# Bias by TensorE and relu on ScalarE in the node pass of a two-layer graph network

### What is the reference?

```python
x = _layernorm(x + _L0_gnn_ref(x, edge_attr_512, ...), axis=-1)   # 64 segment products per edge, summed by dst
# second layer, on x1 = the x above
agg = segment_sum(x[src], dst)
indeg = segment_sum(ones, dst)
h = where(indeg[:, None] > 0, agg, x)
h = einsum('nd,od->no', h, W) + b
h = relu(h)
mean = mean(h, axis=0); var = var(h, axis=0)
h = (h - mean) * rsqrt(var + BN_EPS) * gamma + beta
out = _layernorm(x + h, axis=-1)
```

### What does the change do?

In the node pass TensorE adds b to z by a product of a row of ones with b in three bfloat16 parts. ScalarE reads the result twice: once as a masked relu into a buffer of two, once as a copy without relu into the kept rows. VectorE computes x1 from its own statistics (ScalarE did so before) and adds both h and its squares (GpSimd added the squares before). x is loaded eight tiles ahead, into the rows where z will lie, and x1 goes to a ring of four. Since z now holds b, a sum over several edges holds it too often; a column `repeats`, worked out in the first groups of the path products from two sets of small products, counts the surplus, and the edge pass subtracts b times that count. The relu of the residual pass is joined to its scaling.

```diff
 # GpSimd, node pass
-                if exists(i, j - 3):
-                    n, slot, use, rows = tile(i, j - 3)
-                    add_squares(n, (j - 3) % 2, rows)
+            for n in range(NT):
+                _, slot, use, rows = tile(0, n, M)
+                pool.wait_ge(x_loaded[slot], 16 * use + 16)
+                gather(zcols(n)[0:rows], sum0, node_row, n, rows, x_patched[slot],
+                       bounds_check=ET * P - 1, oob_is_err=False)
 # TensorE
+            for t in range(ET):
+                mm = pe.matmul(p_misc[:, t:t + 1], same16[:, t, :], notfirst[:, t:t + 1], start=True, stop=True)
+            mm.then_inc(S["counts_psum"], 1)
...
+                    pe.matmul(p_z[k][0:rows, :], ones3n[:, 0:rows], b3, start=True, stop=False)
                     pe.wait_ge(S["x1_lo_ready"], n + 1)
 # ScalarE, node pass
+                    act.activation(hms[j % 2][0:rows, :], p_z[j % 2][0:rows, :], ACT.Relu, scale=col(noedge, n)[0:rows]
+                                   ).then_inc(S["hm_ready"], 1)
+                    act.copy(zcols(n)[0:rows], p_z[j % 2][0:rows, :]).then_inc(S["z_ready"], 1)
...
-                    act.activation(ring[0:rows, slot, :], ring[0:rows, slot, :], ACT.Identity, scale=col(rstd, slot)[0:rows],
-                                   bias=col(nmr, slot)[0:rows]).then_inc(S["x1_ready"], 1)
...
+                    act.wait_ge(S["hm_ready"], n + 1)
...
+                    squares(n, j % 2, hms[j % 2], rows)
+                if exists(i, j + 3):
+                    standard_deviation(*tile(i, j + 3, M), 0)
 # VectorE, node pass
-                    dve.tensor_tensor(zcols(n)[0:rows], zcols(n)[0:rows], negb[0:rows], ALU.max).then_inc(S["h_ready"], 1)
...
+                    dve.tensor_scalar(ring[0:rows, slot % 4, :], zcols(n)[0:rows], col(mv, 2 * (slot % X))[0:rows],
+                                      col(rstd, slot % X)[0:rows], ALU.subtract, ALU.mult).then_inc(S["x1_ready"], 1)
...
+                    dve.tensor_tensor(acc[0:rows, 1, :], acc[0:rows, 1, :], sq[0:rows, j % 2, :],
+                                      ALU.add).then_inc(S["acc2_ready"], 1)
...
-                dve.scalar_tensor_tensor(acc[0:rows, 0, :], rows_in, mask, acc[0:rows, 0, :], ALU.mult,
-                                         ALU.add).then_inc(S["acc_ready"], 1)
+                dve.tensor_tensor(acc[0:rows, 0, :], acc[0:rows, 0, :], rows_in[0:rows, :], ALU.add
+                                  ).then_inc(S["acc_ready"], 1)
 # VectorE, edge pass
-                    add_rows(NT + t - 1, P, sum_rows[(j - 1) % 4], col(cols[:, 6, :], t - 1), True)
+                    dve.tensor_scalar(hm[:], sum_rows[(j - 1) % 4], col(last_c, t - 1), 0.0, ALU.mult, ALU.max
+                                      ).then_inc(S["hm_ready"], 1)
...
-                        last = dve.tensor_tensor(sum_rows[j % 4][:, halves[h]], p_edge(j, h), negb[:, halves[h]], ALU.max)
-                    last.then_inc(S["sum_out"], 1)
+                        dve.scalar_tensor_tensor(sum_rows[j % 4][:, halves[h]], b_rows[:, halves[h]], col(repeats, t),
+                                                 p_edge(j, h)[:], ALU.mult, ALU.add).then_inc(S["rows_out"], 1)
+                if not isinstance(i, int) or j >= 1:
+                    dve.wait_ge(S["hm_ready"], NT + t)
+                    add_rows(NT + t - 1, P, hm, True)
 # VectorE, residual pass
-                    dve.tensor_tensor(zcols(n)[0:rows], zcols(n)[0:rows], p_misc[0:rows, :], ALU.mult).then_inc(S["scaled"], 1)
+                    dve.scalar_tensor_tensor(zcols(n)[0:rows], zcols(n)[0:rows], 0.0, p_misc[0:rows, :], ALU.max, ALU.mult
+                                             ).then_inc(S["scaled"], 1)
```

More of the change, by code:

```diff
@@ L222, in build, with node_steps @@
         out_stored = [sem(f"out_stored{k}") for k in range(X)]
-        def node_steps(eng, step, before, after, first=1):
-            for n in range(-before, first * X):
+        def node_steps(eng, step, before, after, m, first=1):
+            last = NFULL // m - 1
+            for n in range(-before, first * m):
                 step(0, n)
-            with eng.Fori(first, LAST_STEADY) as i:
-                for s in range(X):
+            with eng.Fori(first, last) as i:
+                for s in range(m):
                     step(i, s)
-            for n in range(LAST_STEADY * X, NT + after):
+            for n in range(last * m, NT + after):
                 step(0, n)
@@ L236, in exists, with tile @@
             return not isinstance(i, int) or 0 <= j < NT
-        def tile(i, j):
-            n = i * X + j
+        def tile(i, j, m):
+            n = i * m + j
             rows = NREST if isinstance(i, int) and n == NFULL else P
-            return n, j % X, i + j // X, rows
+            return n, j % m, i + j // m, rows
         def steady(i, n, least):
@@ L298, in store_sum @@
                 sp.dma_start(drows(sum0, t, P), ring[:, 4 + k, :]).then_inc(sum0_stored[k], 16)
-            with sp.Fori(0, ET // 2 - 2) as i:
+            with sp.Fori(0, 3 * GT // 2 - 1) as i:
                 for k in range(2):
                     store_sum(2 * i + k, k)
-            for n in range(4):
-                store_sum(ET - 4 + n, n % 2)
-                sp.dma_start(ring[:, n, :], drows(x, n, P)).then_inc(x_loaded[n], 16)
+            store_sum(3 * GT - 2, 0)
+            sp.wait_ge(S["path_done"], 3 * GT)
+            for n in range(AHEAD):
+                sp.dma_start(zcols(n), drows(x, n, P)).then_inc(x_loaded[n], 16)
+            store_sum(3 * GT - 1, 1)
+            with sp.Fori(3 * GT // 2, ET // 2) as i:
+                for k in range(2):
+                    store_sum(2 * i + k, k)
             for k in range(2):
@@ L347, in out_io @@
                 if exists(i, j + 4):
-                    n, slot, use, rows = tile(i, j + 4)
+                    n, slot, use, rows = tile(i, j + 4, X)
                     if steady(i, n, X):
@@ L352, in out_io @@
                 if exists(i, j):
-                    n, slot, use, rows = tile(i, j)
+                    n, slot, use, rows = tile(i, j, X)
                     sp.wait_ge(S["o_ready"], n + 1)
                     sp.dma_start(drows(out, n, rows), out_rows[slot][0:rows]).then_inc(out_stored[slot], 16)
-            node_steps(sp, out_io, 4, 2)
+            node_steps(sp, out_io, 4, 2, X)
             for slot in range(X):
@@ L471, in _ @@
                 pool.wait_ge(sum0_stored[k], 16 * (ET // 2))
[L473 to L478, removed]
-                if exists(i, j - 3):
-                    n, slot, use, rows = tile(i, j - 3)
-                    add_squares(n, (j - 3) % 2, rows)
[L483 to L493, removed]
+            for n in range(NT):
[3 more added lines that the diff above has]
+                       bounds_check=ET * P - 1, oob_is_err=False)
             for slot in range(X):
                 pool.wait_ge(z_stored[slot], 16 * len(range(slot, NT, X)))
-                pool.wait_ge(x1_stored[slot], 16 * len(range(slot, NT, X)))
+            for slot in range(4):
+                pool.wait_ge(x1_stored[slot], 16 * len(range(slot, NT, 4)))
+            pool.wait_ge(S["acc_ready"], NT)
+            pool.wait_ge(S["sq_ready"], NT)
             pool.wait_ge(S["xT_psum"], NT)
@@ L508, in _ @@
             for n in range(NT):
-                _, slot, use, rows = tile(0, n)
+                _, slot, use, rows = tile(0, n, X)
                 if n >= 2 * X:
@@ L524, in _ @@
             pe.wait_ge(S["flag_ready"], 1)
-            lists = [rows_f[:, k, 0:P] for k in range(3)] + [derived[:, k, :] for k in range(6)]
+            lists = ([rows_f[:, k, 0:P] for k in range(3)] + [derived[:, k, :] for k in range(3)] +
+                     [derived[:, 4, :], derived[:, 5, :], derived[:, 3, :], notfirst_rows])
             for k, m in enumerate(lists):
@@ L555, in same_products @@
                         pe.wait_ge(S["carry_ready"], 2 * (base + t) - 1 + h - (2 if base else 0))
-                    pe.matmul(p_edge(j, h), same[:, j % 2, :], rows[h], start=bool(base), stop=True).then_inc(S["sum_done"], 1)
+                    pe.matmul(p_edge(j, h), same[:, j % 2, :], rows[h], start=first, stop=True).then_inc(S["sum_done"], 1)
             def bank_free(t, base):
@@ L565, in sum_tile @@
                 for h in range(2):
-                    pe.matmul(p_edge(j, h), ident0[:], ring[:, j % 4, halves[h]], start=True, stop=False)
-                same_products(t, j, 0, rows)
+                    pe.matmul(p_edge(j, h), ident0, ring[:, j % 4, halves[h]], start=True, stop=False)
+                same_products(t, j, 0, rows, first=False)
             def msg_halves(at):
@@ L582, in _ @@
                         mm.then_inc(S["wt_psum"], 1)
+                if a == 0:
+                    pe.wait_ge(S["counts_ready"], 2)
+                    for t in range(ET):
+                        for c in range(2):
```

(89 more changed lines are left out.)

168 lines of the change are left out of this document (95 added, 73 removed).

### What does the profiler show before the change?

How to read it: one execution, slowest core, us unless ns; L and a number is a source line. 1 busy time by engine, 2 the same in 40 slices (tenths; PEclk the granted TensorE clock), 3 DMA queues, 4 the chain that set the end, 5 groups by cost and what they waited for, 6 DMA issues and landing times.

```text
span 999.7 us, 14034 instructions
## 1 busy us (share of the span) xinstructions
PE 652.7 (65%) x2374; PEld 410.2 (41%) x2374; DVE 750.5 (75%) x1646; ACT 408.7 (41%) x919; POOL 485.4 (49%) x424
## 2 busy tenths in 40 slices
PE   0000472062070076887888888988599989999998
PEld 0000251051060065666666666766455543333332
DVE  6368887878878804988898988889477856777775
ACT  2000031042050054666666666666377723444444
POOL 5879127437330022656556555556555471444440
PEclk9999997576576596999998998899799999999999
DMA  4673028247251064666666666665488856888885
GB/s 179 192 196 105 0 85 242 83 127 231 63 163 47 0 219 152 225 214 213 211 229 200 212 229 208 210 214 185 140 258 276 264 184 222 275 269 277 275 269 195
DMA packets 94693, 188.34 MB, mean 188 GB/s; under 512 B 16586, under 2 KB 16792, under 8 KB 94286
## 3 DMA queue, kind: packets, MB, share of 16 engines
q1 hardware_dynamic: 69326, 129.97, 38.1%
q0 software_dynamic: 25344, 58.14, 21.0%
HBM read 129.12 MB, written 83.72 MB: 213 GB/s over the span
## 4 chain that ended last, share of the span: by engine, by line
PE 25%; issue 24%; DMA 22%; DVE 12%; DVEq 9%; POOL 4%; ACT 3%; SPq 2%; ACTq 0%; POOLq 0%
DMA ring<-sum,node_row 8%; DMA ring<-in_x 7%; DVE arena L973 4%; POOL arena L423 3%; DMA ring<-z_d,cols_i 3%; DVE arena L962 3%; DVEq L970 3%; PE p_t L692 2%; PE p_sum L692 2%; DMA ring<-x_d 2%; DVEq L973 2%; DVE stat L1010 2%; PE p_t L664 2%; PE p_z L692 2%; PE p_sum L664 2%
## 5 line engine op out<-in xcount | busy, mean ns | idle before, releaser
L973 DVE SCALAR_TENSOR_TENSOR arena<-arena 128x320 f32 x256 | 145.0, 566 | 66.7 <-issue 45.0
L423 POOL DMA_INDIRECT ring<-sum,node_row x79 | 88.6, 1121 | 144.5 <-DMA ring<-in_x 120.3
L962 DVE TENSOR_TENSOR arena<-arena 128x320 f32 x260 | 131.5, 506 | 0.6
L612 PE MATMUL p_z<-W_hi,x_hi 128*128 128x512 f32 (+1 forms) x316 | 131.9, 417 | 0.0
L613 PE MATMUL p_z<-W_lo,x_hi 128*128 128x512 f32 (+1 forms) x316 | 131.4, 416 | 0.0
L423 POOL DMA_INDIRECT arena<-sum,node_row x79 | 78.7, 996 | 108.3 <-DVE arena L1125 90.4
L790 ACT ACTIVATE stdv<-mv,epsc 128x1 f32<-128x1 f32 (+1 forms) x158 | 46.4, 294 | 196.1 <-DVE mv L1014 196.1
L609 PE MATMUL p_z<-W_hi,x_lo 128*128 128x512 f32 (+1 forms) x316 | 96.2, 428 | 45.5 <-DVE x_lo L1033 45.0
L423 POOL DMA_INDIRECT ring<-in_x,cols_i x40 | 43.8, 1095 | 156.6 <-PE p_t L556 135.3
L487 POOL TENSOR_TENSOR acc<-acc,sq 128x512 f32<-128x512 f32 (+1 forms) x79 | 102.2, 1294 | 18.8 <-ACT sq L794 16.4
L1061 DVE SCALAR_TENSOR_TENSOR acc<-arena,noedge,acc 128x512 f32<-128x512 f32 (+1 forms) x79 | 95.1, 1203 | 11.4 <-DVE stat L1010 3.3
(11 more groups left out here) (176 smaller groups left out, 1478.6 us busy)
## 6 DMA issues: line engine op xcount, KB each, us to landing
ring<-in_x SPq DMA_DIRECT2D x78, 256.0 KB, 3.1
x_d<-ring SPq DMA_DIRECT2D x78, 256.0 KB, 2.9
z_d<-arena SPq DMA_DIRECT2D x78, 256.0 KB, 2.2
ring<-x_d SPq DMA_DIRECT2D x78, 256.0 KB, 3.4
sum<-ring SPq DMA_DIRECT2D x60, 256.0 KB, 3.9
out<-xT SPq DMA_DIRECT2D x26, 256.0 KB, 2.7
out<-WT SPq DMA_DIRECT2D x26, 256.0 KB, 2.7
out<-acc SPq DMA_DIRECT2D x26, 256.0 KB, 2.7
```

The costliest lines, as they stand in the source:

```text
L423: pool.indirect_dma_start(dest, None, table, bass.IndirectOffsetOnAxis(index[0:rows, at:at + 1], 0), **bounds).then_inc(done, 16)
L612: pe.matmul(p_z[k][0:rows, :], x1_hi[:, k, c, 0:rows], W_hi[:, c, :], start=False, stop=False)
L962: dve.tensor_tensor(to, to, prod[j % 4].rearrange("p (t s) -> p t s", s=EXT), ALU.add).then_inc(S["path_step"], 1)
L973: dve.scalar_tensor_tensor(prod[j % 4].rearrange("p (t s) -> p t s", s=EXT), part(x_src[k], at[3 * j]), coef[:, bass.ds(q * U + j, 1)], pa ...
```

### What were the times without the change?

| | before |
|---|---|
| median of 3 runs | 998.66 us (994.85 to 1005.83) |
| span of the profiled execution | 999.7 us, 14034 instructions |
| PE busy | 652.7 us (65%) |
| DVE busy | 750.5 us (75%) |
| ACT busy | 408.7 us (41%) |
| POOL busy | 485.4 us (49%) |
| moved by DMA | 188.34 MB, mean 188 GB/s |

### What was predicted before the run?

VectorE, its masked sum slowed beside GpSimd's add, was taken to end last in the node pass. Saving 0.3 x 79 = 23 us, less about 5 for preparation and 3 for the edge pass, gave -15: 983 us, range 955 to 1006.

### What happened to the run time?

The edit cost 0.75% of the run time.

| | before | after |
|---|---|---|
| median of 14 runs each | 1001.39 us (994.85 to 1009.26) | 1011.65 us (1006.66 to 1014.21) |
| ratio to before, 95% interval | 1 | 1.0075 (1.0051 to 1.0100) |
| span of the profiled execution | 999.7 us | 1009.2 us |

A forecast was written before the change was run, and what follows sets the result against it.

The forecast's parts named there:

- What bounds the node pass before: Node pass before: VectorE ends last, its masked sum averaging 1.21 us, one 2.42 us while GpSimd's add of squares ran beside.
- VectorE's work after: Node pass: VectorE's work falls to 3.4 us a tile instead of 3.7, free of the waits.
- The step that failed first: the loop: Node pass: ScalarE's root, statistics, x1, transposes, products and hand-overs close a loop of 7.6 us over two tiles, 3.8 a tile.
- The mis-sized term: the product with b: Node pass: TensorE gets one short matmul, about 0.2 us a tile.
- TensorE's floor: Node pass: TensorE's floor rises to 3.5 us a tile, from about 3.4 us busy.
- TensorE's room: Node pass before: TensorE is busy 84% of a tile's 4.1 us, about 3.4 us.
- The edge pass: Edge pass, VectorE busy 18.6 of 25 us: a third step per tile and the surplus column may cost 3 us.
- Preparation: Path products: small VectorE steps cost about 5 us.
- The residual pass: Residual pass: stays as it is.
- The other side: Node pass: loop over ScalarE and VectorE takes 4.2 us a tile through hand-overs, kernel 1013 us; slower by over 1%: 0.16.

### Why was the prediction wrong?

The main cause: the change took GpSimd's add out of VectorE's way and gave nearly all of that back in the same pass. The add was worth 46 us of the node pass: with it left out of the kernel before, the pass took 276.3 us instead of 322.5 and the kernel 0.9577 of its time. But the new order closes a loop of waits between TensorE and VectorE, 4.06 us a tile, and the small product with b stands in it. With that product left out of the kernel after, the node pass took 283.3 us instead of 319.4, and the kernel 0.971 of before against 1.0075; with the product kept and the loop cut at another place the pass took 302.2 us. On top of that the edge pass lost 9 us, and the other stages together 4, which no run explains.

- What bounds the node pass before: right. The prediction said that VectorE ends last because its masked sum is held up by GpSimd's add. With the add left out the masked sum fell from 1.21 to 0.75 us, a tile from 4.13 to 3.54, and the kernel by 4.2%. The granted clock of the pass rose with it, from 0.95 to 1.00 between 500 and 550 us; at most 17 of the 46 us could be that, an estimate: from 400 us on the lower clock, 0.50, held for 34 us in all. The steps that it touched were not the long ones. The Trainium skill, "SBUF — State Buffer", section "SBUF: two separate sides", says that VectorE and GpSimd share a pair of ports under an exclusive lock, and that a VectorE operation with two inputs from SBUF can be blocked by a GpSimd operation that reads SBUF for the whole of an instruction. The trace agrees: each of the 48 masked sums that overlapped the add ended 0.55 or 0.56 us after the add's end, and took up to 2.59 us, against 0.76 us for those that did not touch it. The page also says that the operation that starts first gets the pair. The recorded starts don't bear that out: the masked sum of 2.42 us began 0.58 us before the add, and it was still the one that waited.
- VectorE's work after: 3.4 us a tile were forecast, 37.86 us busy of 50 at 4.09 a tile are 3.1. The terms named with it don't give 3.4: 3.7 less 0.69 and 1.21, plus two adds of 0.69 and x1 of 0.5, is 3.7. The one-column step of 0.42 us for x1's offset, which the change removed as well, was missing from them and brings it to 3.3. Right in direction, and not what set the pace.
- The step that failed first: the loop. The prediction closed a loop over ScalarE's steps, root, x1, transposes and products in two tiles, 7.6 us or 3.8 a tile. The loop that bound the kernel runs over VectorE and TensorE alone, in one tile: x1, transposes, product with b, low products (those with x_lo), x_lo into its only buffer, statistics, x1, 4.06 us in the chain of waits. ScalarE stood 42.6 us of 100 waiting for TensorE. With x1 put ahead of x_lo the kernel fell to 0.9873 of before, with two buffers for x_lo to 0.9893, both 3.9 us a tile. The loop was to be read from the diff: the wait of x_lo for the low products of the tile before was in the kernel already, and x1 had moved behind x_lo on the same engine, where ScalarE had written it before. ScalarE's path is close behind: once the loop is cut, VectorE waits 20.1 us of 100 for ScalarE's root.
- The mis-sized term: the product with b. It was put at 0.2 us a tile, for which no row was given, and TensorE's floor at 3.5. Left out, it gave 0.46 us a tile and 36 us in the node pass. TensorE's own work with it is 3.79 us, from one tile's transposes to the next in the kernel that had x1 first; the shortest such steps of the kernel before are 3.19 to 3.21 us. So even the forecast 3.8 a tile left TensorE nothing to spare.
- TensorE's room: the prediction read it off the busy time, 84%. The Trainium skill, "Trainium Kernel Development and Optimization", section "Performance Expectations", warns that "matmul busy time (the `TensorMatrix` row) is a bad metric for how close a kernel is to roofline, because matmuls are pipelined". The traces agree: TensorE shows 48.52 us busy of 50 in the kernel after, and with the loop cut the tiles followed each other in 3.87 instead of 4.09 us, 6% more of them in the same time.
- The edge pass: 3 us were forecast and 8.9 measured. That VectorE would get near the limit was seen; the 0.25 us wait for its own add, with one buffer for hm (the masked relu), was not. With a second buffer the pass took 73.4 us, before the change 73.0.
- Preparation: 5 us forecast, 2.5 measured up to the first x_lo. The residual pass, called unchanged, took 3.8 us less, and the batch norm 3.1 us more; neither was tried, and both stages differ by about 3 us also between kernels whose only difference lies in another stage.
- The other side was named with 1013 us and 4.2 us a tile, near to the 1011.65 and 4.09 that came, but put down to hand-overs over ScalarE. That its number came near is luck.

### What carries over to other kernels?

When work is taken from a bounding engine, the next bound is often not an engine but a loop of waits: follow every single-buffered tile through the order of instructions of each engine and add the loop up in the new order before counting the gain. A small product on TensorE between others is to be priced by what it adds from start to start of its neighbours, not by its columns. Where one engine both reads and rewrites a single buffer, as VectorE did with the masked relu, it waits for its own last instruction to end; a second buffer took the 0.25 us a tile away here.

### What did the runs show of the hardware?

- A product of 3 rows in bfloat16 with 512 columns, set between float32 transposes and float32 products, cost 0.46 us a tile, twice the 0.23 us at which the float32 products of 512 columns follow each other. The weight loader stood 0.17 us before it and 0.23 us after it in every tile from 500 to 600 us. Which property of it (the type, the three rows, the other accumulation) brings the gaps was not tried.
- GpSimd's add held VectorE's masked sum until it had ended: 48 masked sums overlapped it, and each ended 0.55 or 0.56 us after it. The one-column step from two small tiles was held as well, 1.06 us on average in the 23 cases of overlap against 0.16 us in the 50 without. GpSimd's add itself took 1.27 to 1.31 us every time.
- VectorE's statistics of x, with one input, and its x_lo, with one of two inputs from PSUM, had full overlaps with the add and stayed at 0.69 us. The maximum, with two inputs from SBUF, never overlapped it by more than 0.1 us, so its unchanged 0.69 us says nothing on whether it would be held.
- From the start of VectorE's add to the start of a relu that waits for that add it is 0.93 us, the mean of 28 in the edge pass; where the relu has another buffer and need not wait, 0.60 us.
